# A graph layer on one core: three VectorE products of the edge loop issued in pieces

**Profiler page.** The page is one execution under the profiler, slowest core; times in us unless marked ns, Lnnn a source line. Parts: engine busy times, 40 slices in busy tenths (PEclk is TensorE's granted clock), DMA queues, the critical chain, the costliest instruction groups (busy, mean ns, idle before and its releaser), DMA issues. The chain is left out here.

```text
span 4313.1 us, 85878 instructions
## 1 busy us (share of the span) xinstructions
PE 3407.6 (79%) x24677; PEld 2478.0 (57%) x24677; DVE 2674.5 (62%) x5936; ACT 1351.5 (31%) x4294; POOL 2731.3 (63%) x2666
## 2 busy tenths in 40 slices
PE   4888747777777777879999999999975346777774
PEld 2333324555555555558888888888854135666663
DVE  9888886666666666666767676676654535144022
ACT  3656521111111111124444444444411022233221
POOL 4566538888888888888888888888885020320232
PEclk8766669889989988889999999999987668889998
DMA  2222123353343343343333333333333144564575
GB/s 63 77 77 75 66 67 101 100 152 102 101 150 101 100 148 100 100 150 103 100 102 100 102 101 100 101 100 102 99 95 84 52 133 144 178 204 152 188 238 159
DMA packets 300552, 492.43 MB, mean 114 GB/s; under 512 B 76192, under 2 KB 215262, under 8 KB 300184
## 3 DMA queue, kind: packets, MB, share of 16 engines
q0 software_dynamic: 94960, 262.48, 21.5%
q1 hardware_dynamic: 198460, 222.19, 16.3%
q10 hardware_dynamic: 7020, 6.40, 0.5%
HBM read 393.60 MB, written 97.27 MB: 114 GB/s over the span
## 5 line engine op out<-in xcount | busy, mean ns | idle before, releaser
L760 POOL DMA_INDIRECT room<-table,room x1760 | 2077.0, 1180 | 473.9 <-issue 445.2
L1790 PE MATMUL bank<-room 128*128 128x260 f32 x3520 | 984.5, 429 | 79.4 <-DVE room L1363 77.7
L1790 PEld LDWEIGHTS bank<-room 128*128 128x128 f32 x3520 | 709.6, 212 | 239.2 <-DVE room L1363 107.7
L1363 DVE TENSOR_TENSOR room<-room 128x1024 f32<-128x1024 f32 x440 | 537.5, 1222 | 325.9 <-ACT room L972 324.9
L1766 PE MATMUL bank<-ident,room 128*128 128x128 f32 x1760 | 304.2, 298 | 244.5 <-DVE room L1342 242.7
L1383 DVE TENSOR_TENSOR room<-room 128x1024 f32<-128x1024 f32 x392 | 476.7, 1216 | 0.0
L964 ACT ACTIVATE OHT<-bank 128x512 bf16<-128x512 f32 x440 | 262.7, 597 | 644.8 <-PE bank L1766 644.7
L1354 DVE TENSOR_TENSOR room<-bank,room 128x16 f32<-128x16 f32 x440 | 75.6, 172 | 507.7 <-DMA room<-table,room 250.1
L1766 PEld LDWEIGHTS bank<-ident,room 128*128 128x128 f32 x1760 | 193.6, 146 | 314.4 <-DVE room L1342 218.5
L1711 PE MATMUL bank<-room 128*128 128x264 f32 (+1 forms) x588 | 308.2, 665 | 65.7 <-issue 34.5
L972 ACT ACTIVATE room<-room 128x16 f32<-128x16 f32 x440 | 94.9, 216 | 845.9 <-DVE room L1357 795.2
(11 more groups left out here) (278 smaller groups left out, 5137.1 us busy)
## 6 DMA issues: line engine op xcount, KB each, us to landing
room<-in_W1x SPq DMA_DIRECT2D x119, 514.0 KB, 3.8
room<-table,room POOLq DMA_INDIRECT x1760
kv_dram<-room SPq DMA_DIRECT2D x49, 324.0 KB, 2.2
room<-kv_dram SPq DMA_DIRECT2D x196, 81.0 KB, 1.9
room<-xs_dram SPq DMA_DIRECT2D x119, 128.0 KB, 3.8
y_dram<-room SPq DMA_DIRECT2D x119, 128.0 KB
xs_dram<-room SPq DMA_DIRECT2D x10, 1408.0 KB, 15.4
q_dram<-room SPq DMA_DIRECT2D x49, 192.0 KB, 1.9
```

Source lines behind the costliest of these rows:

```text
L760: pool.indirect_dma_start(G[:, k.slot, u, :], None, table, bass.IndirectOffsetOnAxis(ap=ixbuf[:, k.slot, u:u + 1].bitcast(I32), axis=0)).t ...
L1363: dve.tensor_tensor(Gw[:, h, :, 0:C].rearrange("p u (h d) -> p u h d", h=GH), G[:, s, :, 0:C].rearrange("p u (h d) -> p u h d", h=GH), ove ...
L1790: ins = pe.matmul(pbank[1 + h][:, 0:TW], OH[:, s, u, :], Gw[:, h, u, :], start=(u == 0), stop=(u == U - 1))
```

**Old kernel.**

| | us |
|---|---|
| median of three runs | 4318.14 |
| profiled execution, its own time | 4314.93 |
| span of its profile | 4313.1 |
| busy: PE (TensorE) | 3407.6 (79%) |
| busy: DVE (VectorE) | 2674.5 (62%) |
| busy: ACT (ScalarE) | 1351.5 (31%) |
| busy: POOL (GpSimd) | 2731.3 (63%) |

**Computes.**

```python
# graph attention, 4 heads of 64
Wh_j  = Wh[edge_col]
e     = exp(leaky_relu(a_src . Wh[edge_row] + a_dst . Wh_j) - max)
alpha = e / segment_sum(e, edge_row)[edge_row]
h_new = segment_sum(Wh_j * alpha, edge_row) + Wh
...
# mixer, 8 heads of 32
kv_mod = einsum('bhni,bhnj,bhne->bhije', kn, kn, vN)
y      = 0.5 * einsum('bhni,bhnj,bhije->bhne', qn, qn, kv_mod) + ...
...
# top-2 of 8 experts, added to the residual
```

**Patch.** The one-hot comparison over four groups is issued as two instructions of two groups, the weighing as four of one group each, and the feature product (two heads x 16 x 32) as four of half a head. The copy of the plain components goes behind the first feature piece. Each semaphore is raised as many times as before; those of the cut instructions by their last piece.

```diff
-            dve.tensor_tensor(OH[:, s, :, :], iota_f[:].unsqueeze(1).to_broadcast([P, U, P]),
-                              row_step[:, bass.ds(k.n, 1), :].rearrange("p a u -> p (a u)").unsqueeze(2).to_broadcast([P, U, P]),
-                              ALU.is_equal).then_inc(oh_done, 1)
+            rows = row_step[:, bass.ds(k.n, 1), :].rearrange("p a u -> p (a u)")
+            for u in (0, 2):
+                ins = dve.tensor_tensor(OH[:, s, u:u + 2, :], iota_f[:].unsqueeze(1).to_broadcast([P, 2, P]),
+                                        rows[:, u:u + 2].unsqueeze(2).to_broadcast([P, 2, P]), ALU.is_equal)
+            ins.then_inc(oh_done, 1)
...
-            over_h = Gw[:, h, :, C:TW].unsqueeze(3).to_broadcast([P, U, GH, GD])
-            dve.tensor_tensor(Gw[:, h, :, 0:C].rearrange("p u (h d) -> p u h d", h=GH),
-                              G[:, s, :, 0:C].rearrange("p u (h d) -> p u h d", h=GH), over_h, ALU.mult).then_inc(gw_done, 1)
+            for u in range(U):
+                ins = dve.tensor_tensor(Gw[:, h, u, 0:C].rearrange("p (h d) -> p h d", h=GH),
+                                        G[:, s, u, 0:C].rearrange("p (h d) -> p h d", h=GH),
+                                        Gw[:, h, u, C:TW].unsqueeze(2).to_broadcast([P, GH, GD]), ALU.mult)
+            ins.then_inc(gw_done, 1)
...
-            dve.tensor_tensor(f.rearrange("p h (d i) -> p h d i", i=MD), over(x, [[XD, 2], [0, h], [1, MD]]),
-                              over(x, [[XD, 2], [1, h], [1, MD]]), ALU.mult).then_inc(feat_done, 1)
+            d = h // 2
+            for p in range(4):
+                head, lo = p // 2, p % 2 * d
+                ins = dve.tensor_tensor(f[:, head, lo * MD:(lo + d) * MD].rearrange("p (d i) -> p d i", i=MD), over(x, [[0, d], [1, MD]], head * XD),
+                                        over(x, [[1, d], [1, MD]], head * XD + lo), ALU.mult)
+                if p == 0:
+                    dve.tensor_copy(ft[:, :, h:h + MD], over(x, [[XD, 2], [1, MD]])).then_inc(feat_done, 1)
+            ins.then_inc(feat_done, 1)
             dve.tensor_tensor(ft[:, :, 0:h], over(x, [[XD, 2], [1, h]]), over(x, [[XD, 2], [1, h]], h), ALU.mult).then_inc(feat_done, 1)
-            dve.tensor_copy(ft[:, :, h:h + MD], over(x, [[XD, 2], [1, MD]])).then_inc(feat_done, 1)
```

**After the run.** The kernel now needs 3.5% less time.

The changed kernel takes 4164.96 us, the median of 8 runs (4158.18 to 4177.26), against 4317.64 us for the kernel before in the same session. The ratio is 0.9647 (95% interval 0.9635 to 0.9658): 152.7 us less, 3.5%.

What follows compares the result with a forecast made beforehand. The prediction took GpSimd to bound the key steps and TensorE the query steps. Gains of 125 us in key steps and 15 us in the last 36 gave 4318 - 140 = 4178 us, range 4115 to 4260.

Steps and rivals of the forecast that it cites:

- That GpSimd bounds the key steps, and that a gather waits for the end of the VectorE instruction that runs when it starts: Key steps: GpSimd sets the pace at 6.06 us a step; a gather cannot begin before the running VectorE instruction ends.
- That the wait shrinks to a third, 0.6 of 0.92 us a step, 125 us over the key steps: Key steps: a piece holds gathers about a third as long, returning some 0.6 of 0.92 us a step, 125 us altogether.
- That an extra instruction costs 0.07 us and VectorE stays below GpSimd: Key steps: seven more VectorE instructions add 0.5 us a step; VectorE then needs 4.5 to 5 us, below GpSimd.
- That the 196 steps with query features (query steps) stay as they are because TensorE fills them: Query steps: TensorE is busy 499.41 of 500 us, so these 196 steps stay as they are.
- That the last 36 steps, which carry no features, give 15 us: Last 36 steps, which carry nothing else: they were given a gain of 15 us.
- The way to slower: back-to-back pieces keep a gather out as one instruction would: VectorE pieces: without a wait between them they block gathers like one instruction, giving some 4350 us; chance of slower 0.11.

**Why the prediction was right.**

The main cause: in the 208 steps with key features (key steps) GpSimd sets the pace with four indirect gathers a step, and these were held off by long VectorE instructions that take both operands from SBUF. Cut into pieces they let a gather in after a third of the time. Waiting, the part of a gather beyond the 0.945 us that it takes undisturbed, fell from 0.959 to 0.312 us a step, and these steps from 1272.2 to 1137.9 us. That is 134 of the 141 us between the two profiled spans.

That the forecast gain of 140 us meets these 141 us so closely is in part luck: the key steps gave 9 us more than forecast, the last 36 steps 5 us less. The medians lie 153 us apart, some 12 us more than the two profiled executions; nothing here says which steps these 12 us belong to.

- **That GpSimd bounds the key steps, and that a gather waits for the end of the VectorE instruction that runs when it starts.** Right, with a condition that was not named: both operands in SBUF. With the instructions whole, and one operand of each read from PSUM in the key steps (constants, so that two of the products are left out), gathers took 953 ns in place of 1180, a key step 5.09 us in place of 6.12 and the kernel 4103.71 us. The trace before showed it already: 89 gathers started while VectorE added a step's row sums, an instruction of 0.43 us with one operand in PSUM, with 0.1 us or more of it to go, and waited 2 ns on average. The Trainium skill, "SBUF — State Buffer", section "Who interferes with whom", states that a VectorE instruction with two SBUF inputs contends with a GpSimd instruction that reads SBUF; this case's runs agree, 0.96 us of waiting a step with two SBUF operands against 0.03 us with one. The same section reports that `tensor_tensor` did not stall a DMA issued from GpSimd; here, with indirect gathers, it does, by up to 1.03 us a gather, and the measurement decides.
- **That the wait shrinks to a third, 0.6 of 0.92 us a step, 125 us over the key steps.** Right: 0.647 of 0.959 us, 134 us. By the instruction that held the gather off, over the whole trace: product 181 to 71 us, one-hot 125 to 51 us, weighing 100 to 45 us.
- **That an extra instruction costs 0.07 us and VectorE stays below GpSimd.** Right: pieces of 256 elements start 0.335 us apart, so a step has 0.49 us more VectorE time; GpSimd's idle time in the key steps is still its own issue time, 94.1 of 98.5 us.
- **That the 196 steps with query features (query steps) stay as they are because TensorE fills them.** Right for the result, +0.4 us. But it was only half of the reason: before the change GpSimd filled them as well. With six of the eight contractions of feature products a step taken off TensorE there, the kernel before stayed at 4330.93 us, while the changed kernel fell to 4040.97 us. With the full TensorE work 0.50 us a step of waiting, some 98 us in all, was saved there and bought nothing, because TensorE needs 6.08 us a step.
- **That the last 36 steps, which carry no features, give 15 us.** Too high: they gave 9.7 us.
- **The way to slower: back-to-back pieces keep a gather out as one instruction would.** It did not decide the time, but it is there in part. Of the 157 gathers that were held off after starting in a piece of the product 68 were not let in at the next boundary but only towards the end of the last piece, after 0.5 to 0.97 us. Only 8 of them lie in key steps; the other 60 lie in query steps, where waiting costs nothing. Of the gathers that started in a piece of the weighing or a half of the one-hot none waited longer than 0.26 us. One of the 68:

```profile
1223.53 1.08 DVE L1390 TENSOR_TENSOR room<-room 128x256 f32<-128x256 f32 x3
1223.62 1.85 POOL L760 DMA_INDIRECT room<-table,room  x1 [0.30 <-issue]
```

It starts in the first of three pieces and is let in at 1224.52, near the end of the third. Others at the same place, with the same spacing of pieces, were let in at the first boundary; what decides was not tried and stays open.

The number of boundaries by itself does not settle the gain. With as many instructions, but pieces of 768, 128, 64 and 64 elements (one-hot 384 and 128), the kernel took 4208.95 us, ratio 0.9741, against 0.9647 for even pieces. That it lost no more is due to where gathers fall: the fourth gather of a key step came to start mostly in the short pieces of the weighing and waited 0.07 us on average. With whole instructions it started at the head of the product in 84 of 208 steps and inside the weighing in 93, and waited 0.64 us.

**What to carry to other kernels.**

Where GpSimd issues indirect gathers at the pace of the loop, look at the spread of their durations: gathers of 0.95 us beside others of 1.4 and 1.97 us were waits for a VectorE instruction with two SBUF operands here, and they are worth their sum only in the steps that GpSimd bounds. Cutting a long VectorE instruction with two SBUF operands cost 0.07 us a piece here and returned two thirds of the waits; reading one operand from PSUM returned nearly all of them with VectorE instructions no longer than before. That run read constants; what it costs to bring gathered rows into PSUM first was not tried. Before counting on a stage, take each of its limits away in turn: two engines can fill it at the same height, and then the gain of freeing one does not show.

**What the runs showed of the hardware that was not expected.**

- A gather that starts inside a VectorE instruction with one operand in PSUM is hardly delayed: 953 ns on average against 945 ns undisturbed, with 1215 ns instructions running.
- The two engines fall into step. With whole instructions the fourth gather of a key step started at one of two places in 177 of 208 steps, at the head of the product or inside the weighing, and had 0.64 of the 0.96 us of waiting; with uneven pieces it slid to the weighing's short pieces and had 0.07 us.
- A boundary between back-to-back pieces does not always let a gather in. 68 of 157 gathers held off in the product's pieces got in only towards the end of the last one, while among the weighing's pieces, equally long (0.42 us) and equally spaced (0.335 us), none waited longer than 0.26 us. With uneven pieces 34 more sat through three short pieces of the product.
